# Query channels projected, rotated and stacked by halves in turn, between the first logits

## The diff under test

A tile `q_parts` of its own holds the high and low parts of each query set, where `nat` held them after the keys' parts. The order on the three engines is changed: set 0 alone is turned, split and stacked first; the transposes of the later tokens come right after set 0's projections, in banks 6 and 7; both projections of set 1 and all those of sets 2 and 3, the last two key slots and stacks 1 to 7 lie between the logits of pairs 0 to 12. Banks and waits follow from that. The operations, their sizes and their number stay the same.

```diff
@@ -112,7 +112,8 @@
               nc.sbuf_tensor("nat", [P, 2, 2, TOK], F32R) as nat,
               nc.sbuf_tensor("m_r", [32, SEQ], F32R) as m_r,
               nc.sbuf_tensor("mxs", [P, 2, 2, 4, 2, 4], F32R) as mxs,
-              nc.sbuf_tensor("sel", [P, 2, 4, P], F32R) as sel):
+              nc.sbuf_tensor("sel", [P, 2, 4, P], F32R) as sel,
+              nc.sbuf_tensor("q_parts", [P, 4, 2, 512], F32R) as q_parts):
             pass
         arena = sb("arena", [P, ARENA])
 
@@ -1056,13 +1057,17 @@
 
         def key_rows_pe(pe, slot):
 
-            c, bank = slot // 4, 2 * (slot % 2)
+            c, bank = slot // 4, key_bank(slot)
             pe.wait_ge(T["sel"], 8)
             pe.wait_ge(T["kp"], 5 * c + 5)
             if slot < 2:
                 pe.wait_ge(M["h"], 2 + 4 * EXPERTS)
+            elif slot < 6:
+                pe.wait_ge(T["ks"], slot - 1)
+            elif slot == 6:
+                pe.wait_ge(T["qs"], 2)
             else:
-                pe.wait_ge(T["ks"], slot - 1)
+                pe.wait_ge(T["ks"], 7)
             for th in range(2):
                 for part in range(2):
                     mm = nc.tensor.matmul(ps[:, bank + th, :], key_sel[:, part, slot % 4, :],
@@ -1070,16 +1075,19 @@
             mm.then_inc(T["ks_ps"], 1)
 
         def key_rows_act(act, slot):
-            bank = 2 * (slot % 2)
+            bank = key_bank(slot)
             act.wait_ge(T["ks_ps"], slot + 1)
             nc.scalar.activation(ks[:, slot, :], ps[:, bank:bank + 2, :].rearrange("p a b -> p (a b)"),
                                  ACT.Identity, bias=ones_at[:, :]).then_inc(T["ks"], 1)
 
+        def key_bank(slot):
+            return (0, 2, 0, 2, 0, 2, 6, 6)[slot]
+
         def proj_bank(s):
-            return (4, 6, 2, 4)[s]
+            return (4, 2, 4, 2)[s]
 
         def stack_bank(k):
-            return (4, 6, 4, 6, 2, 2, 4, 2)[k]
+            return (4, 6, 2, 4, 2, 4, 2, 4)[k]
 
         def att_pe(pe):
             def project(s, k):
@@ -1087,9 +1095,9 @@
                 th, c = s // 2, s % 2
                 if k == 0:
                     if s == 1:
-                        pe.wait_ge(M["acc"], 8 + 8 * EXPERTS)
-                    if s == 3:
-                        pe.wait_ge(T["qs"], 3)
+                        pe.wait_ge(T["ks"], 6)
+                    if s >= 2:
+                        pe.wait_ge(T["qs"], 2 * s - 3)
                     pe.wait_ge(L["xnT"], 4 + 2 * th + 2)
                 for kk in range(2):
                     mm = nc.tensor.matmul(ps[:, proj_bank(s) + k, :], (wq, wq_sw)[k][:, kk, c * P:(c + 1) * P],
@@ -1100,14 +1108,18 @@
 
                 th, c = k // 4, k % 4 // 2
                 pe.wait_ge(T["part1" if th else "part"], c + 1)
-                if k in (1, 4, 6):
-                    pe.wait_ge(*{1: (T["rope"], 4), 4: (T["qraw"], 1), 6: (T["qraw"], 2)}[k])
-                if k in (2, 3, 5, 7):
-                    pe.wait_ge(T["qs"], {2: 1, 3: 2, 5: 5, 7: 6}[k])
+                if k in (0, 2):
+                    pe.wait_ge(T["rope"], k + 2)
+                if k == 1:
+                    pe.wait_ge(L["xnT"], 4 + 4)
+                if k in (3, 4):
+                    pe.wait_ge(T["qraw"], k - 2)
+                if k > 4:
+                    pe.wait_ge(T["qs"], k - 1)
                 for slot in range(2):
                     for part in range(2):
                         mm = nc.tensor.matmul(ps[:, stack_bank(k) + slot, :], sel[:, part, 2 * (k % 2) + slot, :],
-                                              nat[:, c, part, th * 512:(th + 1) * 512], start=(part == 0), stop=(part == 1))
+                                              q_parts[:, k // 2, 1 - part, :], start=(part == 0), stop=(part == 1))
                 mm.then_inc(T["sel_ps"], 1)
 
             def rows_of(n, j):
@@ -1199,42 +1211,40 @@
             key_rows_pe(pe, 5)
             project(0, 0)
             project(0, 1)
+            ln_half_pe(pe, 2, 1, 6)
+            project(1, 0)
+            stack(0)
+            project(1, 1)
+            logits(0, None)
+            stack(1)
+            logits(1, None)
+            project(2, 0)
+            logits(2, None)
+            project(2, 1)
+            logits(3, None)
+            stack(2)
+            logits(4, None)
             key_rows_pe(pe, 6)
-            key_rows_pe(pe, 7)
-            project(1, 0)
-            project(1, 1)
-            stack(0)
-            stack(1)
-            pe.wait_ge(T["ks"], 7)
-            logits(0, None)
-            stack(2)
-            logits(1, None)
-            stack(3)
-            logits(2, None)
-            pe.wait_ge(T["ks"], 8)
-            ln_half_pe(pe, 2, 1, 2)
-            logits(3, None)
-            project(2, 0)
-            logits(4, None)
-            project(2, 1)
             logits(5, None)
             project(3, 0)
             logits(6, None)
             project(3, 1)
             logits(7, None)
+            key_rows_pe(pe, 7)
+            logits(8, None)
+            stack(3)
+            pe.wait_ge(T["ks"], 8)
+            max_rows(0)
+            logits(9, None)
             stack(4)
-            logits(8, None)
-            pe.wait_ge(T["qs"], 4)
-            max_rows(0)
+            logits(10, None)
             stack(5)
-            logits(9, None)
+            logits(11, None)
             stack(6)
-            logits(10, None)
+            logits(12, None)
             stack(7)
-            for n in range(11, AHEAD - 2):
-                logits(n, None)
-            pe.wait_ge(T["qs"], 8)
             for n in range(2):
+                pe.wait_ge(T["qs"], 7 + n)
                 logits(AHEAD - 2 + n, n)
             for n in range(PAIRS):
                 na = n + AHEAD if n + AHEAD < PAIRS else None
@@ -1279,7 +1289,7 @@
             def high_set(s):
                 th, c = s // 2, s % 2
                 act.wait_ge(T["rot1" if th else "rot"], c + 1)
-                nc.scalar.copy(nat[:, c, 0, th * 512:(th + 1) * 512], turned[:, s, 0, :]).then_inc(T["hi"], 1)
+                nc.scalar.copy(q_parts[:, s, 1, :], turned[:, s, 0, :]).then_inc(T["hi"], 1)
 
             def rows_out(k):
                 act.wait_ge(T["sel_ps"], k + 1)
@@ -1296,18 +1306,21 @@
             ln_half_act(act, 2, 0, 4)
             key_rows_act(act, 4)
             key_rows_act(act, 5)
+            ln_half_act(act, 2, 1, 6)
             high_set(0)
+            rows_out(0)
+            high_set(1)
+            rows_out(1)
+            raw_set(2)
+            rows_out(2)
             key_rows_act(act, 6)
+            high_set(2)
+            raw_set(3)
             key_rows_act(act, 7)
-            high_set(1)
-            for k in range(4):
-                rows_out(k)
-            ln_half_act(act, 2, 1, 2)
-            for s in range(2, 4):
-                raw_set(s)
-            for s in range(2, 4):
-                high_set(s)
-            for k in range(4, 8):
+            rows_out(3)
+            rows_out(4)
+            high_set(3)
+            for k in range(5, 8):
                 rows_out(k)
 
             def exps(n):
@@ -1351,14 +1364,13 @@
 
             def low_set(s):
                 dve.wait_ge(T["hi"], s + 1)
-                v.tensor_tensor(nat[:, s, 1, 0:512], turned[:, s, 0, :], nat[:, s, 0, 0:512].bitcast(F32), ALU.subtract
+                v.tensor_tensor(q_parts[:, s, 0, :], turned[:, s, 0, :], q_parts[:, s, 1, :].bitcast(F32), ALU.subtract
                                 ).then_inc(T["part"], 1)
 
+            ln_half_scale(dve, 3, 1)
             turn_set(0)
+            low_set(0)
             turn_set(1)
-            low_set(0)
-            low_set(1)
-            ln_half_scale(dve, 3, 1)
 
             def head_max(n):
                 U, m = n // 8, n % 8
@@ -1397,6 +1409,8 @@
             dve.sem_inc(T["attn"], 1)
             for n in range(AHEAD):
                 head_max(n)
+                if n == 0:
+                    low_set(1)
                 if n == 7:
                     max_split(0)
                 if n == 8:
@@ -1434,9 +1448,8 @@
                 g.tensor_tensor(turned[:, s, 0, :], turned[:, s, 0, :], turned[:, s, 1, :], ALU.add).then_inc(T["rot1"], 1)
 
             def low_set(s):
-                c = s - 2
                 pool.wait_ge(T["hi"], s + 1)
-                g.tensor_tensor(nat[:, c, 1, 512:TOK], turned[:, s, 0, :], nat[:, c, 0, 512:TOK].bitcast(F32), ALU.subtract
+                g.tensor_tensor(q_parts[:, s, 0, :], turned[:, s, 0, :], q_parts[:, s, 1, :].bitcast(F32), ALU.subtract
                                 ).then_inc(T["part1"], 1)
 
             for s in range(2, 4):
```

## The program it belongs to

```python
q = (x @ Wq).reshape(b, n, N_HEADS, HEAD_DIM)
k, v = jnp.split(ctx @ Wkv, 2, axis=-1)
...
q = apply_axial_rope(q, pos_map)
k = apply_axial_rope(k, ctx_pos_map)
scale = 1.0 / np.sqrt(HEAD_DIM).astype(np.float32)
logits = jnp.einsum('bqhd,bkhd->bhqk', q, k) * scale
w = jax.nn.softmax(logits, axis=-1)
attn = jnp.einsum('bhqk,bkhd->bqhd', w, v)
attn = attn.reshape(b, n, N_HEADS * HEAD_DIM)
return attn @ Wout + bout
```

## The kernel as it stood

| | |
|---|---|
| median of 3 runs | 771.9 us |
| the profiled execution: its own time | 774.53 us |
| the profiled execution: span | 772.4 us |
| mean granted TensorE clock | 0.873 |
| busy: TensorE, VectorE, ScalarE, GpSimd | 639.5, 513.9, 350.3, 171.0 us |

### Profiler output for the unedited kernel

How to read it: one execution, slowest core, us unless ns; L and a number is a source line. 1 busy time by engine, 2 the same in 40 slices (tenths; PEclk the granted TensorE clock), 3 DMA queues, 4 the chain that set the end, 5 groups by cost and what they waited for, 6 DMA issues and landing times.

```text
span 772.4 us, 10253 instructions
## 1 busy us (share of the span) xinstructions
PE 639.5 (83%) x3360; PEld 439.7 (57%) x3361; DVE 513.9 (67%) x816; ACT 350.3 (45%) x460; POOL 171.0 (22%) x183
## 2 busy tenths in 40 slices
PE   4847777768889999999879999987628999999982
PEld 2212322224768788887444455444527888888871
DVE  4799999995575655666556799814465565565535
ACT  2553434351734333435424577770215656656520
POOL 2542232321043940001050011100022322222210
PEclk9568798997898999999965699999559999999996
DMA  4100000002101111100010222015108311111005
GB/s 98 41 0 0 0 0 0 0 0 63 47 1 42 41 41 41 52 3 1 0 56 12 94 66 91 26 36 195 54 21 283 104 37 37 34 34 39 29 14 170
DMA packets 32504, 36.82 MB, mean 48 GB/s; under 512 B 6825, under 2 KB 28828, under 8 KB 32476
## 3 DMA queue, kind: packets, MB, share of 16 engines
q1 hardware_dynamic: 30268, 30.42, 12.6%
q0 software_dynamic: 2208, 6.03, 2.6%
HBM read 31.07 MB, written 5.11 MB: 47 GB/s over the span
## 4 chain that ended last, share of the span: by engine, by line
PE 71%; DVE 15%; issue 7%; ACT 4%; DMA 1%; POOL 1%; SPq 0%; DVEq 0%; ACTq 0%; POOLq 0%
PE ps L794 11%; PE ps L1773 11%; PE ps L1758 9%; PE ps L456 7%; PE ps L1121 5%; PE ps L806 5%; PE ps L1168 4%; PE ps L1767 2%; DVE arena_high L384 2%; PE ps L1095 2%; PE ps L1109 2%; PE ps L450 2%; DVE arena L303 1%; PE ps L1190 1%; DVE arena_high L379 1%
## 5 line engine op out<-in xcount | busy, mean ns | idle before, releaser
L456 PE MATMUL ps<-arena_high,ident 128*128 128x512 f32 x128 | 76.4, 729 | 39.2 <-DVE arena_high L384 39.2
L1367 DVE TENSOR_REDUCE arena<-ps 128x2 f32<-128x512 f32 x128 | 82.3, 685 | 26.6 <-PE ps L1121 25.6
L1863 DVE TENSOR_TENSOR up_r<-arena,up_r 128x1024 fp32r<-128x1024 f32 x46 | 56.3, 1225 | 65.6 <-ACT up_r L1815 65.6
L794 PE MATMUL ps<-xr,gu_r 128*128 128x512 f32 x384 | 94.8, 405 | 3.6 <-DVE xr L709 1.9
L1773 PE MATMUL ps<-arena,arena_high 128*128 x368 | 85.0, 385 | 1.9 <-ACT arena_high L1825 1.9
L794 PEld LDWEIGHTS ps<-xr,gu_r 128*128 128x128 f32 x384 | 74.4, 197 | 19.3 <-issue 3.9
L1316 ACT ACTIVATE arena<-ps 128x1024 f32<-128x1024 f32 x64 | 65.6, 1025 | 30.5 <-PE ps L1137 29.3
L1773 PEld LDWEIGHTS ps<-arena,arena_high 128*128 128x128 f32 x368 | 69.3, 193 | 11.0 <-issue 2.1
L1758 PE MATMUL ps<-up_r,xt_r 128*128 128x512 f32 x276 | 71.3, 408 | 3.0 <-DVE xt_r L1866 3.0
L379 DVE TENSOR_TENSOR_SCAN arena_high<-arena_high,arena 128x1024 f32<-128x1024 f32 x32 | 71.4, 2271 | 0.0
L456 PEld LDWEIGHTS ps<-arena_high,ident 128*128 128x128 f32 x128 | 28.0, 230 | 72.1 <-DVE arena_high L384 47.4
(11 more groups left out here) (289 smaller groups left out, 1027.1 us busy)
## 6 DMA issues: line engine op xcount, KB each, us to landing
arena<-in_L_ffn_w SPq DMA_DIRECT2D x16, 1024.0 KB, 5.8
arena<-in_L_ffn_Wg SPq DMA_DIRECT2D x8, 256.0 KB, 2.9
arena<-in_L_ffn_Wu SPq DMA_DIRECT2D x8, 256.0 KB, 3.5
arena<-in_L_ffn_Wd SPq DMA_DIRECT2D x8, 256.0 KB, 2.8
X<-in_x SPq DMA_DIRECT2D x1, 1024.0 KB, 6.1
xn_d<-xn SPq DMA_DIRECT2D x1, 1024.0 KB, 4.4
xn<-y_d SPq DMA_DIRECT2D x2, 512.0 KB, 4.3
xnT<-y_d SPq DMA_DIRECT2D x2, 512.0 KB, 6.7
```

The costliest lines, as they stand in the source:

```text
L456: mm = nc.tensor.matmul(ps[:, 4 + 2 * e + th, :], ident[:, :], hC[:, e, th * 512:(th + 1) * 512], start=False, stop=False, skip_group_chec ...
L794: mm = nc.tensor.matmul(ps[:, 2 * f + g, :], gu_r[:, slot, wp, g, c, f * P:(f + 1) * P], xr[:, xp, c, th * 512:(th + 1) * 512], start=(c = ...
L1367: v.tensor_reduce(mx[:, U % 2, :, 4 * (2 * (m % 2) + j) + m // 2], ps[:, j, :].rearrange("p (a k) -> p a k", a=2), AX.X, ALU.max).then_inc ...
L1863: v.tensor_tensor(up_r[:, 1, :, at], up_weights(e, half), up_r[:, 0, :, at].bitcast(F32), ALU.subtract).then_inc(M["w_lo"], 1)
```

## Forecast, written ahead of the run

Nothing was taken as saturated: a chain of hand-overs between TensorE, ScalarE, VectorE and GpSimd bounds the changed stage. The sum was 771.9 - 13.0 - 4.7 + 1 = 755 us, range 749 to 765 us.

## On the chip

The kernel now needs 1.1% more time.

The four executions of the changed kernel took 777.16 to 781.14 us, median 780.11 us. The comparison gives a ratio of 1.0111 with a 95% interval of 1.0057 to 1.0166: slower by 1.1%, where 755 us was forecast.

What follows compares the result with a forecast made beforehand.

Steps and rivals of the forecast that it cites:

- -13.0 us up to the second logits: From first maxima to second logits: earlier maxima and fewer VectorE waits put the second logits at 396.4 instead of 409.44 us.
- -4.7 us for a clock that stays up: About ten pairs up to 441.4 us ran at clock 0.50; without TensorE gaps over about 1.3 us, 4.7 us come back.
- +1 us for unseen gaps: Allowance of about 1 us against the clock's return, for TensorE gaps the prediction did not see.
- the first row maxima 4.4 us earlier: New order with old durations: first stack at about 367.6 us, first maxima at about 371.6 instead of 376.03 us.
- what VectorE would still wait between the two: Between first maxima and second logits, VectorE's waits were to fall from 13.8 to about 4.5 us.
- GpSimd's work over before the stacks needed it: GpSimd gets its first raw half at about 378 instead of 386.6 us, so it finishes before the stacks need it.
- The way to the other side: Denser waits drop the clock near 388 us, stacks take 2.04 us, slow stretch exceeds 40 us: about 774 us; no own chance.

## Afterwards

### Why the prediction was wrong on the measured comparison

**Main cause of the measured +1.1%.** The changed kernel had a second stretch of 55 us at half the TensorE clock in the attention loop (474.1 to 528.7 us of the trace, granted clock 0.50). One of its first four executions was traced; the times of the others (777 to 781 us) and their mean clocks (0.850 to 0.857) say the same of them. The two executions of the kernel before that they were compared with (770.18 and 771.9 us) had none, by their times. The kernel before has the stretch as well: its executions fall into a lower group of 768 to 773 us (8 of 33) and an upper one of 781 to 792 us (25 of 33), and the traces of one of each have spans of 772.4 and 789.1 us and part at 484 us, where the second falls to 0.50. So the stretch costs 16.7 us. That took back the 10.0 us by which the changed kernel was ahead at its second logits. With the stretch in both kernels, and the same clock from the loop to the end, the changed one is 9.8 us ahead (spans of 779.3 and 789.1 us).

The 9.8 us rest on one trace of each kernel. The medians of the upper groups are 9.4 us apart (779.2 and 788.6 us), those of the lower groups 10.0 us (762.1 and 772.1 us), and with extra matmuls that kept both loops at half clock the kernels were 11.7 us apart (835.7 and 847.36 us). In these last two comparisons the clock differs elsewhere: the traced lower execution of the changed kernel was only 5.7 us ahead at the end of the loop, and with the extra matmuls the kernel before fell to half clock before its second logits and the changed one behind them.

In the terms of the forecast's sum: it booked -13.0 us up to the second logits, -4.7 us for a clock that stays up and +1 us for unseen gaps. Measured between the two spans were -10.0 us up to the second logits, -0.6 us in the half-clock stretch behind them, +17.1 us for the second half-clock stretch, which no term of the sum had (16.7 us between the whole spans of the two traces of the kernel before), and +0.2 us behind the loop, in all +6.7 us.

**The gain of the order: right in kind, 3 us too large.** The prediction had the first row maxima 4.4 us earlier and the second logits 13.0 us earlier. The maxima came at 371.48 us, forecast 371.6. The second logits came at 399.43 instead of 396.4 us. The mis-sized term is what VectorE would still wait between the two: forecast 4.5 us beside 20.3 us of work. Measured were 19.28 us of work in 27.95 us, so 8.7 us of waiting, where the kernel before waited 14.4 us. The prediction gives the same work as 19.6 us in one place and 20.3 in the other; the 8.7 us are measured and need neither.

Each projection between two logits held up the next reduction by about 1.1 us. And the forecast had GpSimd's work over before the stacks needed it, which it wasn't: GpSimd began the low part of the last query set only at 393.93 us, since ScalarE cut its high part at 393.23 us, behind the copy of an earlier stack. TensorE waited 0.66 us for it. The last two stacks then ran with the clock at 0.50 (395.6 to 399.0 us), took 1.8 us each and made VectorE wait 2.21 us.

**The clock: the step that failed.** The prediction said that with no TensorE gap over about 1.3 us the clock would mostly stay up, and booked 4.7 us for it. The gaps were smaller still, 0.86 us at most from the first maxima on, and the clock fell all the same: at 395.6 us for 3.4 us, at 402.4 us for 24 us, and at 474.1 us for 55 us. Of the 4.7 us only 0.6 came back: from the second logits to the seventeenth exponentials both kernels have a half-clock stretch, and take 33.1 us before (409.44 to 442.56) and 32.6 us after (399.43 to 431.99).

The fault was to take the gaps in front of the half-clock stretch of the kernel before for its cause, from one trace. Gaps of 2.11 and 2.52 us stood in front of the falls there, but in the changed kernel gaps of 0.66 and 0.86 us stood in front of two falls, and the third came behind 44 us in which TensorE was busy 41.66 us and never idle for more than 0.18 us. The other trace of the kernel before is equal to the first within 0.1 us in the busy time of TensorE, VectorE and ScalarE from 440 to 484 us; it falls to 0.50 at 484 us where the first stays at 1.00. And where extra matmuls made TensorE busy 40.00 of 40 us, the clock stayed at 0.50 for 184 us. The Trainium skill, "TensorE: Matmul & The Clock Gate", section "What's actually happening", says that the gate passes either half or all of the pulses; these traces agree, with 0.50 and 1.00 as the only levels. It says also that the gate goes by how busy the array has been of late; the busy time of the profile doesn't bear that out here, as the numbers above show.

Two readings of the kernel before were off as well. Its half-clock stretch lasted from 392.5 to 436.9 us, 44 us, where the prediction had it from about 396 us on and 40 us long. And by its own rows a slow pair cost (8.87 - 6.51) / 4 = 0.59 us more, so ten of them 5.9 us and not 4.7.

**The way to the other side.** The prediction's strongest way to a loss was a half-clock stretch that starts near 388 us and lasts longer than the old one, for 774 us in all. The clock was the right place, but that the time came near (780.11 us) is luck, for the mechanism was another: not a longer first stretch from a denser mix of waits, but a second one, which began 72 us behind the fall at 402.4 us and which the kernel before has as well. The first one became shorter, 3.4 and 24 us in place of 44. The prediction treated the kernel before as one number, 771.9 us, though the times given with it reached to 787.17 us, and no term of the sum contained this risk of 15 us.

**What stays open.** What starts the second stretch isn't found. It began at the same place in the work in all three traces that have it, 47.8 us behind the rise of the clock (at 484.2 us in the kernel before, 474.1 and 474.5 us in the changed one). Yet the two traces of the kernel before, with and without it, differ by no more than 0.4 us (GpSimd, 5.03 and 4.67 us) in the 44 us ahead of the fall. How much of the 10.0 us at the second logits is the order and how much the clock of that stage (0.75 before, 0.94 after) isn't known either, nor whether the share of executions with the second stretch is the same in both kernels: by their times it was 10 of 11 for the changed kernel in the earlier executions and 1 of 6 in the last ones, on another chip, and 16 of 22 and 9 of 11 for the kernel before.

### What to carry to other kernels

Before forecasting a change of 10 us, look at every time of the kernel before: two groups 16 us apart are worth more than the change, and which group a handful of executions falls into decides the verdict. Compare equal with equal, by the granted clock of the same stretch in both traces, and count executions before saying that a change caused a shift of the clock. The gain of a reordering is read where the reordered stage ends, here the start of the second logits, and followed from there to the end; a gain that is there at 399 us and gone at 529 us was lost between the two, and is looked for there. Extra matmuls meant to keep the clock up need a price from a trace: here they cost about 55 us and kept nothing.

### What the runs showed of the hardware that was not expected

- TensorE's granted clock halved in the middle of a loop that had run at full clock for 47.8 us, with TensorE 95% busy in the last 44 of them (41.66 us) and no gap over 0.18 us in these, and stayed at 0.50 for 55 us with TensorE busy 52.92 of these 55 us. Two traces of one kernel, with it and without it, have spans of 789.1 and 772.4 us.
- 140 extra matmuls did not hold the clock: with them it stayed at 0.50 from 400.3 to 584.6 us in the changed kernel, and the time rose from 779.2 (median of the executions with the second stretch) to 835.7 us. At half clock two of them took 0.79 us by the timeline, so the extra work itself makes most of this rise.
- When the clock falls at full load the loop doesn't take twice as long: four pairs of heads took 8.99 us instead of 6.51 us, 1.38 times as long. TensorE was busy without a gap at half clock and 95% of the time at full clock, so its own work became about 1.46 times as long (8.99 against 6.2 us, an estimate from these shares). Why not twice isn't known.
